# One chain of two attention and expert layers on eight cores: one order per engine, idle products, full-height helper tiles and a last product turned the other way

## The edit

Each engine gets its own list of steps. The own half comes ahead in the first part, the row constants also come as a single row by a DMA of their own, and TensorE multiplies a zeroed tile where it has nothing to do: 24 times at the start, 4 and 4 times in the first part, 24 times ahead of the second expert layer. The helper products get 128 rows, padded with zeros. The pick of experts drops the copies of the top values, the normalisation of the weights moves to the end, and the weights' two float16 parts are masked scores. In the last product 14 of 16 planes keep the weight tile still and stream 256 tokens, into a transposed sum that is turned back; the shared plane is first and is added to the residual early. The output is added and stored in two tiles of 128 tokens.

```diff
-    for stream, step in ORDER:                       # one list for all engines
+PE_ORDER = """
+    set.idle/24/6 own.x_turn set.fold_w set.fold_bias own.fold set.context_kv set.idle/4/3 other.x_turn
+    set.query_keys other.fold own.n1_turn own.scores set.value_out other.n1_turn
+    set.ctx_turn other.scores set.idle/4/0 own.probs_turn own.ca other.probs_turn other.ca set.ctx_rows1 own.n2_turn own.lin1
...
+    late.wo set.idle/24/5 late.z_turn late.route late.gate_up/0 late.gate_up/1 late.gate_up/2 late.shared late.gate_up/3
+    late.gate_up/4 late.gate_up/5 late.gate_up/6
+    late.comb1_turn late.gate_up/7 late.weights/1 late.weights/2 late.down/1 late.weights/3
...
+    late.weights/14 late.down/13 late.weights/15 late.down/14 late.weights/16 late.down/15 late.turn_back late.down/16
+POOL_ORDER = """
+    own.x_stats own.fold other.x_stats set.context_kv set.ctx_stats other.fold own.n1_norm set.value_out
+    other.n1_norm own.ca other.ca set.ctx_unit set.ctx_scaled set.split/1 set.split/4 set.split/5
+    set.split/2 own.lin2 own.n3_norm set.b2_parts set.split/0 set.split/6 other.lin2 other.n3_norm
...
+DVE_ORDER = """
+    own.x_stats own.x_norm set.fold_w set.fold_bias own.fold set.context_kv other.x_stats own.n1_norm
...
+                if name == "idle":
+                    for _ in range(count):
+                        mm(PS[:, at, 0:SH], still[:, 0:P], still[:, :], start=True, stop=True)
...
-        ones = sb("ones", [2 * QUAD, P], F16)
+        ones = sb("ones", [P, P], F16)
+        still = sb("still", [P, 2 * P], F16)
-        sel1 = sb("sel1", [PARTS * E1, EP * P], F16)
+        sel1 = sb("sel1", [P, EP * P], F16)
...
-                    dve.wait_ge(rows_in, 16)
-                    then(v.tensor_tensor(fold_row[:, :], bank(1, SB_)[0:1, 0:P], row["sa_b"][0:1, :], ALU.add))
+                    dve.wait_ge(row_in, 16)
+                    then(v.tensor_tensor(fold_row[:, :], bank(1, SB_)[0:1, 0:P], row0["sa_b"], ALU.add))
...
-                then(v.tensor_copy(top[:, :, 0:k], mx[:, :, 0:k]))
...
+                elif step == ("pick", 2):
+                    dve.wait_ge(score_parts, 1)
+                    for s in range(PARTS):
+                        last = v.scalar_tensor_tensor(part1[:, :, s, :], hit1[:, :, 0:E1], PICK, scorp[:, s, :, :],
+                                                      ALU.is_ge, ALU.mult)
+                    last.then_inc(comb_ready, 1)
...
                 elif name == "down":
-                            last = mm(FFN_PS[:, tile(t)], fa[:, p % 3, tile(t)],
-                                      W("downT", p) if p < EP else W("sh_downT"),
-                                      start=(p + t == 0), stop=(p == PLANES - 1 and t == NT - 1))
+                    if k <= TURNED_PLANES:
+                        last = mm(FFN_T, W("downT", k - 1), slots[k], start=(k == 1), stop=(k == TURNED_PLANES))
...
                 elif name == "ffn_back":
-                    v.tensor_tensor(Y[:, :], FFN_PS[:, 0:SH], X[:, LATE, :], ALU.add).then_inc(y_ready, 1)
+                    for t in range(NT):
+                        dve.wait_ge(ffn_psum, FFN_TURNED + t + 1)
+                        v.scalar_tensor_tensor(Y[:, tile(t)], FFN_PS[t], rscale[:, t:t + 1], o_base[:, tile(t)],
+                                               ALU.mult, ALU.add).then_inc(y_ready, 1)
```

More of the change, by code:

```diff
@@ L54 @@
 QS = 2.0 ** 8
+CS = 2.0 ** 15
 KS = 2.0 ** 5
@@ L98, in last_user @@
     return max((m for m in range(n) if slots[m] == slots[n]), default=None)
-FU_SLOTS = 8
 EARLY = 7
[L103 to L123, removed]
-    set.split/10 late.attn/10 late.attn/11 late.attn/12 set.split/11 late.attn/13 late.attn/14 set.split/12
[L125 to L132, removed]
@@ new lines @@
+"""
+ACT_ORDER = """
+    own.x_turn other.x_turn set.query_keys own.n1_turn own.scores other.n1_turn set.ctx_turn
+    other.scores own.probs_turn set.split/1 other.probs_turn set.ctx_rows1 own.n2_turn set.ctx_scaled own.lin1 set.split/4
+    set.split/5 set.split/2 other.n2_turn set.split/0 other.lin1 set.split/6 own.y_turn own.hidden/0
+    own.hidden/1 own.hidden/2 own.hidden/3 own.hidden/4 own.hidden/5 set.split/7 other.y_turn own.hidden/6
+    own.hidden/7 set.split/8 other.hidden/0 other.hidden/1 other.hidden/2 set.split/3 other.hidden/3
+    own.lat_turn other.hidden/4 own.q_rows other.hidden/5 own.k_rows own.k_high/0 other.hidden/6
+    own.k_high/1 own.q_unit/0 own.q_unit/1 other.hidden/7 own.k_turn/0 own.k_turn/1 own.q_turn/0
+    own.q_turn/1 own.v_rows late.attn/0 late.attn/1 other.lat_turn late.attn/2 late.attn/3 other.k_rows
+    other.k_high/0 other.k_high/1 late.attn/4 late.attn/5 other.v_rows late.attn/6 other.k_turn/0
+    other.k_turn/1 late.attn/7 late.attn/8 late.attn/9 late.attn/10 late.attn/11 late.attn/12 late.attn/13
+    late.attn/14 late.attn/15 late.attn/16 late.attn/17 late.attn/18 late.wo late.z_turn late.route late.score_high
+    late.gate_up/0 late.gate_up/1 late.gate_up/2 late.gate_up/3 late.gate_up/4
+    late.gate_up/5 late.gate_up/6 late.comb1_turn late.gate_up/7 late.gate_up/8 late.gate_up/9 late.gate_up/10
+    late.gate_up/11 late.gate_up/12 late.gate_up/13 late.gate_up/14 late.gate_up/15 late.gate_up/16 late.turn_back
@@ new lines @@
+"""
+POOL_ORDER = """
+    own.x_stats own.fold other.x_stats set.context_kv set.ctx_stats other.fold own.n1_norm set.value_out
+    other.n1_norm own.ca other.ca set.ctx_unit set.ctx_scaled set.split/1 set.split/4 set.split/5
+    set.split/2 own.lin2 own.n3_norm set.b2_parts set.split/0 set.split/6 other.lin2 other.n3_norm
+    set.split/7 set.split/8 own.moe_back set.split/3 own.q_rows own.k_norm other.moe_back
+    other.k_norm set.split/9 late.attn/9 set.split/10 set.split/11 set.split/12 late.wo late.no_norm late.score_low late.gate_up/0
+    late.gate_up/1 late.gate_up/2 late.gate_up/3 late.gate_up/4 late.gate_up/5 late.gate_up/6
@@ new lines @@
+"""
+DVE_ORDER = """
+    own.x_stats own.x_norm set.fold_w set.fold_bias own.fold set.context_kv other.x_stats own.n1_norm
+    other.x_norm set.bias_halves set.context_v set.ctx_stats other.fold own.scores set.value_out other.n1_norm
+    set.ctx_norm own.probs set.consts other.scores own.ca other.probs own.n2_norm
+    other.ca set.ctx_unit set.ctx_rows1 set.ctx_halves own.lin1 other.n2_norm own.lin2 set.ctx_turn1 own.n3_norm set.b2_parts
+    own.y_norm other.lin1 set.shift own.y_turn own.gate0 other.lin2 own.out/0 own.out/1 other.n3_norm
+    own.out/2 own.out/3 other.y_norm own.out/4 other.y_turn own.out/5 other.gate0 own.out/6 own.out/7
+    own.moe_back other.out/0 other.out/1 own.lat_norm other.out/2 own.lat_turn other.out/3 own.q_rows
+    own.k_rows other.out/4 own.k_low/0 own.q_unit/0 other.out/5 own.q_unit/1 own.k_low/1 own.q_low/0
+    own.q_low/1 own.k_norm other.out/6 own.q_turn/0 own.q_turn/1 other.out/7 other.moe_back late.attn/0
+    other.lat_norm late.attn/1 other.lat_turn late.attn/2 late.attn/3 other.k_rows other.k_low/0 late.attn/4
+    late.attn/5 other.k_norm other.k_low/1 late.attn/6 set.split/9 late.attn/7 late.attn/8 late.attn/9
+    set.split/10 late.attn/10 late.attn/11 late.attn/12 set.split/11 late.attn/13 late.attn/14 set.split/12
+    late.attn/15 late.attn/16 late.attn/17 late.attn/18 late.wo late.no_norm late.z_norm late.z_turn
+    late.pick/0 late.pick/1 late.pick/2 late.shared late.pick/3 late.weigh/1 late.weigh/2 late.gate_up/7 late.weigh/3
+    late.weigh/4 late.gate_up/8 late.weigh/5 late.weigh/6 late.gate_up/9 late.weigh/7 late.gate_up/10
+    late.weigh/8 late.gate_up/11 late.weigh/9 late.gate_up/12 late.weigh/10 late.gate_up/13 late.weigh/11
+    late.gate_up/14 late.weigh/12 late.gate_up/15 late.weigh/13 late.gate_up/16 late.weigh/14
+    late.weigh/15 late.weigh/16 late.ffn_back
@@ L144, in steps @@
     return out
-ORDER = steps(ORDER_TEXT)
 BY_VECTOR = 9
-SPLIT_ORDER = [step[1] for stream, step in ORDER if stream == SETUP and step[0] == "split"]
+HIGH_ORDER, SPLIT_ORDER = ([step[1] for stream, step in steps(text) if stream == SETUP and step[0] == "split"]
+                           for text in (ACT_ORDER, POOL_ORDER))
 def width(cols):
@@ L242, in two_layer_kernel @@
         row = {name: RW[:, at:at + n] for name, (at, n) in offsets(ROWS).items()}
+        row0 = {name: RW0[:, at:at + n] for name, (at, n) in offsets(ROWS).items()}
         split_at = offsets(SPLIT)
@@ L260, in plane16 @@
         def plane16(which, p, part):
-            if p == EP:
+            if p == 0:
                 return piece16(len(PIECES) - 1, part)[:, which * P:(which + 1) * P]
-            per = PIECE // P
-            return piece16(FIRST_G + 2 * (p // per) + which, part)[:, p % per * P:(p % per + 1) * P]
+            per, e = PIECE // P, p - 1
+            return piece16(FIRST_G + 2 * (e // per) + which, part)[:, e % per * P:(e % per + 1) * P]
         ident = W("ident")
@@ L298, in two_layer_kernel @@
```

(89 more changed lines are left out.)

189 lines of the change are left out of this document (103 added, 86 removed).

## The program it belongs to

```python
x = x + _L0_xattn_ref(_layernorm(x), ctx, ...)   # diagonal self attention, attention on 32 context rows, FF 512
x = x + _L0_ffn_ref(_layernorm(x), ...)          # 8 experts, top 2, all computed, weighted by comb
x = x + _L1_xattn_ref(ctx, _layernorm(x), mask)  # 512 queries over 512 own tokens and 32 context rows, 8 heads
x = x + _L1_ffn_ref(_layernorm(x), ...):
    scores = sigmoid(xf @ gate_weight.T)
    group_scores = (scores + bias).reshape(T, 8, 4).max(-1)    # 4 of 8 groups stay
    masked = where(group stays, scores + bias, 0)              # 6 of 32 experts are taken
    tw = scores at the 6; tw = tw / (tw.sum(-1) + 1e-20) * 2.5
    for each of 32 experts: acc += combine[:, e] * ((silu(xf @ g.T) * (xf @ u.T)) @ dn.T)
    return acc + (silu(xf @ shared_gate.T) * (xf @ shared_up.T)) @ shared_down.T
```

## The kernel as it stood

| | |
|---|---|
| time before, median of 2 runs | 160.75 us (159.75 to 161.74) |
| time of the profiled execution | 161.86 us |
| its span on the slowest core (core 4) | 160.1 us |
| spans of the cores | 153.2 to 160.1 us |
| busy share PE / DVE / ACT / POOL | 83% / 55% / 45% / 38% |
| chain that ended last, by engine | PE 60%, DVE 23%, issue 5%, DMA 5%, ACT 4%, POOL 2% |
| largest lines of that chain | L500 8%, L631 8%, L739 7%, DMA of the row constants 5% |
| mean granted TensorE clock by core | 0.914 to 0.965 |

### Its profile

How to read it: one execution, slowest core, us unless ns; L and a number is a source line. 1 busy time by engine, 2 the same in 40 slices (tenths; PEclk the granted TensorE clock), 3 DMA queues, 4 the chain that set the end, 5 groups by cost and what they waited for, 6 DMA issues and landing times.

```text
span 160.1 us, 2351 instructions; the slowest of 8 cores (153.2 to 160.1 us)
## 1 busy us (share of the span) xinstructions
PE 132.2 (83%) x813; PEld 95.7 (60%) x813; DVE 87.5 (55%) x290; ACT 72.0 (45%) x145; POOL 60.3 (38%) x84
## 2 busy tenths in 40 slices
PE   0379998798857899999599799999980768999993
PEld 0155442497644766664376688989960544777772
DVE  1286656555388588976987246212036492345451
ACT  3010313252444225467694879867841473222210
POOL 3123502819949516463545106871203071300000
PEclk9999999999996999999968999999998585999999
DMA  5797999000000000000000000000000000000000
GB/s 158 214 315 268 336 281 309 22 0 0 6 0 1 0 0 4 2 2 0 0 0 4 0 0 0 4 0 0 0 4 0 0 0 0 0 6 2 0 0 33
DMA packets 2092, 7.89 MB, mean 49 GB/s; under 512 B 544, under 2 KB 1104, under 8 KB 1696
## 3 DMA queue, kind: packets, MB, share of 16 engines
q1 hardware_dynamic: 1744, 7.64, 14.7%
q10 hardware_dynamic: 336, 0.10, 0.3%
HBM read 7.61 MB, written 0.13 MB: 48 GB/s over the span
## 4 chain that ended last, share of the span: by engine, by line
PE 60%; DVE 23%; issue 5%; DMA 5%; ACT 4%; POOL 2%; SPq 1%; DVEq 0%
PE PS L500 8%; PE PS L631 8%; PE PS L739 7%; DMA s_RW<-rows 5%; PE PS L442 4%; DVE s_X L1257 4%; PE PS L443 3%; PE PS L444 3%; PE PS L523 3%; PE PS L733 2%; DVE s_stat L1148 2%; PE PS L685 2%; PE PS L686 2%; PE PS L437 2%; DVE s_nrm L1163 2%
## 5 line engine op out<-in xcount | busy, mean ns | idle before, releaser
L978 POOL TENSOR_TENSOR s_rstd<-s_ve,s_mhalf 128x2 f32<-128x2 f32 x14 | 10.0, 712 | 30.8 <-DVE s_ve L1158 30.8
L880 ACT ACTIVATE s_pr<-PS,s_shift,s_rnk 128x256 f32<-128x256 f32 x32 | 16.2, 561 | 3.9 <-PE PS L686 3.9
L631 PEld LDWEIGHTS PS<-s_vt,s_pr 128*128 128x128 f32 x128 | 15.8, 191 | 1.0 <-issue 0.2
L631 PE MATMUL PS<-s_vt,s_pr 128*128 128x65 f32 x128 | 16.4, 271 | 0.0
L903 ACT ACTIVATE s_er<-PS 128x256 f32<-128x256 f32 x17 | 6.5, 384 | 14.7 <-PE PS L444 13.7
L816 ACT ACTIVATE s_er<-PS,s_slab 128x256 f32<-128x256 f32 x16 | 7.4, 472 | 9.8 <-PE PS L444 9.8
L739 PE MATMUL PS<-s_slab,s_pr 128*128 128x128 f32 x68 | 11.8, 299 | 0.0
L587 PE MATMUL PS<-s_slab,s_er 128*128 128x128 f32 x64 | 11.5, 302 | 0.0
L993 POOL TENSOR_TENSOR s_nnk<-s_ssk,s_mhalf 128x8 f32<-128x8 f32 x4 | 6.7, 1679 | 11.8 <-DVE s_ssk L1285 11.6
L442 PE MATMUL PS<-s_xh,s_gbuf 128*128 128x256 f16 x34 | 10.5, 308 | 0.0
L443 PE MATMUL PS<-s_xl,s_gbuf 128*128 128x256 f16 x34 | 10.5, 308 | 0.0
(11 more groups left out here) (234 smaller groups left out, 313.5 us busy)
## 6 DMA issues: line engine op xcount, KB each, us to landing
s_gbuf<-slab SPq DMA_DIRECT2D x1, 2176.0 KB, 18.4
s_slab<-slab SPq DMA_DIRECT2D x1, 1360.0 KB, 21.7
s_slab<-slab SPq DMA_DIRECT2D x1, 1024.0 KB, 13.5
s_slab<-slab SPq DMA_DIRECT2D x1, 768.0 KB, 9.5
s_RW<-rows SPq DMA_DIRECT2D x1, 532.0 KB, 7.8
s_slab<-slab SPq DMA_DIRECT2D x1, 516.0 KB, 10.4
s_slab<-slab SPq DMA_DIRECT2D x1, 404.0 KB, 4.0
s_X<-x SPq DMA_DIRECT2D x2, 128.0 KB, 3.9
```

The source lines that it names most:

```text
L631: last = mm(PV[g][t][:, h % HG * DV:(h % HG + 1) * DV], both(pr[:, n % SLOTS, :], j)[:, tile(t)], vt[:, 2 * kp + j, h, :], start=False, st ...
L880: last = nc.scalar.activation(both(pr[:, k % SLOTS, :], j), both(SIM[SIM_BANK[k]], j), ACT.Exp, bias=shift[:, :], scale=rnk[:, hf, t, hd:h ...
L978: g.tensor_tensor(rstd[:, s, :], ve[:, s, :], mhalf[:, 0:NT], ALU.pow).then_inc(rstd_ready[s], 1)
```

## On the chip

Run time went up by 3.3%.

The kernel got slower: 165.9 us median (164.7 to 166.69, 11 runs) against 160.18 us (159.75 to 161.89, 10 runs), a ratio of 1.033 with a 95% interval of 1.0285 to 1.0379. The profiled execution of after took 165.56 us and has a span of 163.7 us on core 1; the cores lie between 158.5 and 163.7 us.

The account below looks back on a forecast made before the run. TensorE was taken to bound the first part and last stage, sharing the path with VectorE between. 160.75 - 8 - 2 - 8 = 142.75, with about 1.25 given back for uncovered stalls: 144.0 us, range 138 to 151.

Parts of the forecast that it names:

- GpSimd's chain of norms and splits: First part: from 26.87 us GpSimd owes about 20 us before the experts' first product, started not much earlier by the new order.
- The way to the other side: First part gains no speed, splits come late, idle products delay ready work, last stage's gain eaten: about 165 us; slower 0.02.
- The first part's speed: First part, TensorE: earlier start near 7 us and idle products shrink some 25 us of products by a third to half; 8 us.
- The middle: Middle: 16-row helper's two stalls cost about 0.2 us per expert product in 16, but VectorE is close behind; 2 us.
- The last stage: Last stage, TensorE: filled weight wait 2.5 us, faster planes 5 us, idle products 0.5 us; 8 us together.
- The price of a plane: Last stage: 1.2 us in place of 1.50 without helper stalls and with fewer weight loads; 5 us over 16 planes.
- The term for the wait: Last stage: shorter pick and three more gate and up pairs ahead fill TensorE's 2.06 us wait for weights; about 2.5 us.
- The 24 idle products ahead: Before the last stage: 24 idle products on TensorE spare some slow products, about 0.5 us.

## Afterwards

### Why the prediction was wrong

The forecast was 144.0 us, a gain of 16.75; measured were 165.9 us, a loss of 5.7.

**The cause of the loss.** The new lists put the product of the context rows with the second layer's key and value weights behind the other half's cross attention: it starts at 37.27 us in place of 21.69. GpSimd needs its result for the norms and the scaling of the context keys, and these and four weight splits stand ahead of the own half's next inverse deviation in its list; it is busy with them nearly all the time from 40.62 to 54.3. ScalarE and VectorE too have the context's parts ahead of the own half's ReLU. With only the context steps moved back to where they were, the changed kernel took 158.69 us, by the ratios to the kernel before 7.6 us less. With only these steps moved late in the kernel before, that took 173.47 in place of 161.26 us. With the context product left late, but the own half no longer behind its followers and three weight splits moved into GpSimd's idle time, the changed kernel took 161.66 us, by the same ratios about 4.5 us less.

**The step that failed.** The prediction said of GpSimd's chain of norms and splits, which began at 26.87 us, that "the new order doesn't start them much earlier", and took its start as unchanged. With the new lists it started 13.75 us later, at 40.62. I had GpSimd's 20 us of norms and splits as a bound and the right start of it from the rows, but took the start over to the new kernel without asking which step ahead of it on TensorE feeds it, and where that step now stands. The way to the other side that the prediction named had "GpSimd's splits come later than the own half needs them" and a time of about 165 us, near what was measured, but slower had a chance of 2%. That its time was so near is luck: idle gaps did follow the idle products and the splits did come late, but the idle products were no cost, since without them the kernel took 168.26 us, and the late context product was not in it.

**The first part's speed (8 us, none came).** The premise was too large. The prediction read from the slowest core of before that TensorE is slow until about 38 us and counted 25 us of slow products. That holds on cores 4 and 5 alone. On the other six TensorE became fast between 18 and 26 us; two of them slowed down again for a time between 28 and 33. The same product, first on core 4 and then on core 3:

```profile
26.55 1.22 PE L523 MATMUL PS<-s_QK,s_feat 128*128 128x256 f32 x2 [0.65 <-ACT s_feat L758]
25.82 0.70 PE L523 MATMUL PS<-s_QK,s_feat 128*128 128x256 f32 x2 [0.66 <-ACT s_feat L758]
```

And the speed that the idle products gave didn't last. A pair of 128x128 float32 instructions took 0.49 us at 7.78, and 0.80 us in the kernel without idle products. Then TensorE waited 3.37 us for VectorE's normalised rows, and the pair took 0.80 us again at 15.27. From 12.9 to 37.5 us the granted clock is 0.57 on that core, which is mostly the 1.2 GHz level, and 0.68 to 0.77 on the others. TensorE was busy for 18.87 of those 24.6 us. The Trainium skill, "TensorE: Matmul & The Clock Gate", Part 1, has it that "the default state is throttled, and activity releases the throttle"; the trace agrees with that, with 0.49 us behind 5.02 us of idle products and 0.80 us behind the wait. I had taken the raised speed as something that stays.

Even with the context steps early again the first expert product came at 51.2 to 54.6 us on the eight cores, against 46.8 to 49.6 on cores 0 to 3 of before, while the own half's fold product started more than 2 us earlier. TensorE waited 3.11 us for the other half's probabilities; by VectorE's rows that is because its new list has the own half's cross attention statistics ahead of them. With the own half's lin1 (its first FF product) put ahead of the other half's steps as well the time was 160.24 us, no better.

**The middle (2 us, none came).** From the first expert product to the attention the time was 38.8 us in the median of the cores, 38.9 before. VectorE is busy for 8.95 of the 10 us from 70 to 80 in after, and a shorter helper product on TensorE doesn't show.

**The last stage (8 us, 5.0 came).** The price of a plane was right: 1.20 us estimated, 1.20 measured. The Trainium skill, "TensorEngine Tiling (Array Packing)", Tiling Modes, Key Properties, says that switching the tiling mode drains TensorE; the spacing of 0.21 us on either side of the 64-row product before, and of 0.11 at the 128-row one after, agrees with that. By these spacings about 0.20 of the 0.30 us is the taller helper's and 0.11 the turned down product's (0.43 in place of 0.54); no run took one of them alone.

The term for the wait, 2.5 us, was mis-sized. The wait for the weights was 2.06 us on the slowest core and 1.4 to 1.6 on cores 0 to 3. All idle time of TensorE in the stage was only 1.9 to 2.1 us there, and other short waits took its place: in after it is still 1.1 to 2.2, 0.6 less in the median. The weights were ready 5.6 us after the rows were turned (139.9), 2.6 us sooner than before (8.2), and TensorE turned them at 143.13, behind seven gate and up pairs. That delay can have cost little, since TensorE had these products to do and stood idle for 0.28 us between 135.3 and 143.1.

The 24 idle products ahead, counted with 0.5 us, gave about 0.8: the stage took 27.35 us without any idle products and 26.56 with them, in the median. They ended at 132.3 and the rows came at 134.28. On three cores the products behind that wait of 1.97 us were fast at once; on the other five they were slow at first, on the slowest core until 138.75.

**What stays open.** No run moved the other half's probabilities ahead of the own half's statistics on VectorE, so how much that place would give back of the first part's other loss (4.3 us between the medians of cores 0 to 3, with the context steps early) isn't known. The 56 idle products gave 0.8% together, within the intervals. The 2 us that the kernel before lost in its middle part with late context steps were not followed up.

### What to carry to other kernels

When one list of steps is turned into one per engine, follow each long chain that changes engines back to its first link, and check where that link now stands on its own engine, above all where it feeds the slowest engine. A step that isn't needed soon still has to start soon if some 14 us of a slow engine hang on it. An engine that takes its steps in the order of a list turns one late input into a wait for all that is behind it: put work that needs nothing into its idle time, and the critical half's steps ahead of the late one.

Work that only raises TensorE's speed pays if real products follow it without a long wait: look at what the next wait will be before pricing the speed. And read a price from several cores: the slowest one had slow products that six of the eight didn't have.

### What the runs showed of the hardware

The granted clock of a window can read 1.00 while TensorE works at half its speed. In the kernel without idle products it read 1.00 from 10 to 30 us, and a pair of 128x128 float32 instructions took 0.80 us there. In the kernel after, where the granted clock reads 0.62 and 0.52 in those windows, it took 0.80 us too, and 0.49 us at 7.78 us. In the kernel before, the pair took 0.80 us at 10.89 under a granted clock of 1.00.

GpSimd takes 1.64 us for a power of 128x8 elements (L1027) and 0.71 us for one of 128x2 (L1057). The low part of a weight split of 128x512 elements (L1051) takes 1.15 to 1.62 us.

A wait of TensorE doesn't end its fast stretch everywhere alike. Behind the idle products and a wait of 1.97 us ahead of the second expert layer, four instructions with 32 columns took 0.63 us together on cores 3, 6 and 7 and 1.06 us on the other five.
